# Attention's scores from two fp32r halves of each number on the two halves of PE's rows

## The chip, the cores and the metric

One core of one Trainium2 chip runs the kernel. The metric is the device time of one execution in microseconds. The kernel before takes 1648.57 us, the median of 3 runs (1647.91 to 1649.91).

## What is computed

A float32 tensor of 4 sequences of 1024 tokens, 128 features, goes through two layers in one launch: a token mix, attention, a token mix, a mixture of 8 experts (2 of them for each token) with a shared one, a recurrence, and the mixture once more. The change touches attention. Cut to what matters:

```python
q = rope((x @ w_q).reshape(B, S, 16, 8))      # 16 heads of 8 features
k = rope((x @ w_k).reshape(B, S, 4, 8))       # 4 key heads, each for 4 query heads
v = (x @ w_v).reshape(B, S, 4, 8)
scores = einsum('bhqd,bhkd->bhqk', q, k) / sqrt(8)
out = einsum('bhqk,bhkd->bhqd', softmax(scores), v) @ w_o
```

## The kernel before

Attention has three stages. `project_stage` makes q, k and v in 8 chunks of 512 tokens, rotates them and splits each q and k into PARTS = 3 numbers of bf16 whose sum is the float32 value (ACT rounds, DVE and POOL subtract: `q_split1`, `q_rest`, `q_split2`, `q_split3`). SP stores the parts in DRAM (`store_queries`, `store_keys`), as `q_split3` and `k_split3` come, and then loads the first unit (`load1`). POOL's queue holds, in order, a chunk's rotation (L486), the zeroing of the values (L489, L491), the ones in the rows for the maxima (L496) and each chunk's last split (L501).

`attention_stage` goes over U = 16 units, a unit being one sequence and one key head with its G = 4 query heads. A product of two numbers of three parts has nine terms, and each term has 8 features, so the contraction is SPLIT = 72 rows: `Units.load` brings the parts of q repeated (broadcast) and those of k, so that row by row all terms meet. Each unit is used twice:

- for the maxima (`pass1`, L724): 32 tiles of 128 queries by 1024 keys, each made by two matmuls of 512 columns into one of two PSUM tiles of two banks (`s1_ps`), from which DVE takes the row maximum (`take_maximum`, L816). 16 tiles are a half unit.
- for the weights (`scores`, L740): the scores are made once more, transposed, 128 keys by 512 queries for each of four heads, with two more rows (AUG = 74) that hold minus the maximum in two parts, so that ACT takes the exponential at once (L890). Two banks (`st_ps`) hold these scores. The product with the values (`values`, L750) is a matmul of 128 rows by 32 columns for each head, the four heads in four quarters of the columns; its 9th column sums the weights.

A half unit is 512 queries: KT = 8 steps of 128 keys. In each step PE does scores 0 and 1, the values of the step before, scores 2 and 3, and the two `pass1` tiles of the next unit, all in its program's order. After the second step the sums, which DVE copied to SBUF (`copy_sums`, L842), are turned by four transposes (`turn_sums`, L761) into a bank of their own (`small_ps`) and DVE divides them (`scale_sums`). Ahead of the fourth step the maxima are turned (`turn_maxima`, L732) into the same bank; DVE splits them (`split_maxima`), and SP moves them into the two extra rows of `q2` by DMA (`put_maxima`, L664). Semaphores carry every dependence between engines:

```python
def scores(i, n, half, kt, r):
    m = half * 32 + kt * 4 + r
    bank, ahead = score_bank(i, n, m)
    after(pe, s["exp_done"], unit(i, n) * 64 + m + 1 - ahead)
```

The first unit's maxima have no scores beside them (the prologue), and the last unit has no maxima beside it; there `score_bank` takes the banks of `s1_ps` too, four in all. SP's queue in each unit: `load1` of the unit after next, `load2` of the next, then the maxima. POOL only copies values.

## Time and profile before

| | |
|---|---|
| median of 3 runs | 1648.57 us |
| profiled execution, its span | 1649.2 us |
| PE, weight loads, DVE, ACT, POOL busy | 86%, 46%, 66%, 54%, 21% |
| first score for the maxima | 117.31 us |
| main loop of attention, clock 1.00 | 168 to 866 us |
| last copy of the sums | 900.37 us |

The profile is of one execution. Each row of a group gives engine and line, what is written and read, the count, then busy time, mean duration and idle time before it with what ended it. In the timeline a row gives start, length and how many instructions were merged. PEld is PE's weight load and PE the matmul; a matmul's length includes its way through the array, so that starts, not lengths, add up.

### The profile page before, as it was taken

The numbers are of one execution on the slowest core, as the hardware profiler recorded it, in microseconds if no ns is written. First come the engines' busy times: TensorE is split into PE (matmuls) and PEld (weight loads), VectorE is DVE, ScalarE is ACT, GpSimd is POOL, SyncE is SP. The second block draws the span as 40 slices with busy tenths as digits, with TensorE's granted clock in tenths as the row PEclk, the third lists the DMA queues.
The fourth block names the chain that finished last, engine by engine and source line by source line (L and its number), as shares of the span: only waits on it lengthen the run. The fifth ranks groups of instructions, "written<-read, shape, count | busy, mean of one in ns | idle before, by whom it ended". The sixth has DMA issues, their size and how long they took to land. (4 is left out here: it accounts for less than half of the span.)

```text
span 1649.2 us, 29123 instructions
## 1 busy us (share of the span) xinstructions
PE 1412.6 (86%) x8120; PEld 759.5 (46%) x8121; DVE 1084.7 (66%) x1904; ACT 893.7 (54%) x1989; POOL 340.2 (21%) x343
## 2 busy tenths in 40 slices
PE   4778999999999999999999675949994668769991
PEld 3431333333333333333332573539994454469991
DVE  4878888888888888888881685315553753235552
ACT  5331777777777777777778752215542522134540
POOL 1240000000000000000000104734443106724444
PEclk9885999999999999999999877969997768979996
DMA  7623011111100111111000000112122001112215
GB/s 236 244 85 94 9 37 37 36 36 36 36 15 22 36 36 36 36 36 36 12 8 1 1 1 26 54 50 63 59 61 89 27 1 43 53 53 60 61 50 159
DMA packets 65984, 85.31 MB, mean 52 GB/s; under 512 B 13794, under 2 KB 54120, under 8 KB 63232
## 3 DMA queue, kind: packets, MB, share of 16 engines
q1 hardware_dynamic: 57216, 67.59, 13.8%
q0 software_dynamic: 8704, 16.93, 2.9%
q8 instruction: 32, 0.52, 0.1%
q14 instruction: 32, 0.26, 0.1%
HBM read 51.68 MB, written 33.57 MB: 52 GB/s over the span
## 5 line engine op out<-in xcount | busy, mean ns | idle before, releaser
L816 DVE TENSOR_REDUCE attend_maxima<-attend_s 128x1 f32<-128x1024 f32 x512 | 602.8, 1219 | 100.1 <-PE attend_s L724 99.2
L890 ACT ACTIVATE attend_weights<-attend_st 128x512 f32<-128x512 f32 x992 | 538.4, 594 | 227.4 <-PE attend_st L740 227.4
L740 PE MATMUL attend_st<-mix_q,mix_k 74*128 74x512 bf16 x992 | 309.5, 386 | 0.3 <-ACT attend_weights L890 0.3
L724 PE MATMUL attend_s<-mix_k,mix_q 72*128 72x512 bf16 x1024 | 281.5, 396 | 12.8 <-SPq L63 7.9
L750 PE MATMUL attend_pv<-attend_weights,attend_v 128*32 128x512 f32 x2048 | 274.5, 608 | 0.6 <-ACT attend_weights L890 0.6
L740 PEld LDWEIGHTS attend_st<-mix_q,mix_k 74*128 74x128 bf16 x992 | 77.5, 97 | 311.1 <-ACT attend_weights L890 280.2
L1404 POOL DMA_INDIRECT results<-moe_experts_y,moe_experts_index x144 | 141.5, 983 | 198.0 <-DVE moe_experts_y L1392 192.3
L724 PEld LDWEIGHTS attend_s<-mix_k,mix_q 72*128 72x128 bf16 x1024 | 98.1, 98 | 154.4 <-DVE attend_maxima L816 31.7
L1375 DVE TENSOR_TENSOR moe_experts_hidden<-moe_experts_silu,moe_experts_up 128x352 f32<-128x352 f32 x144 | 75.1, 521 | 125.8 <-ACT moe_experts_silu L1352 120.0
L705 POOL COPY attend_v<-mix_values 128x256 f32 (+1 forms) x16 | 6.4, 402 | 699.4 <-PE attend_pv L750 697.2
L1352 ACT ACTIVATE moe_experts_silu<-moe_experts_gate 128x352 f32<-128x352 f32 x144 | 66.8, 464 | 150.6 <-PE moe_experts_up L1315 150.6
L1338 PE MATMUL moe_experts_down<-w_down,moe_experts_ht 128*128 (+1 forms) x864 | 121.0, 276 | 0.1
L1338 PEld LDWEIGHTS moe_experts_down<-w_down,moe_experts_ht 128*128 128x128 f32 (+1 forms) x864 | 107.7, 191 | 1.4 <-issue 0.5
L1180 DVE TENSOR_TENSOR moe_shared_hidden<-moe_shared_silu,moe_shared_up 128x512 f32<-128x512 f32 (+1 forms) x48 | 33.0, 686 | 89.2 <-ACT moe_shared_silu L1229 89.2
L1382 DVE TENSOR_TENSOR moe_experts_xt_lower<-moe_experts_turn,moe_experts_xt_upper 128x128 fp32r<-128x128 f32 x144 | 42.0, 291 | 67.5 <-ACT moe_experts_xt_upper L1364 61.1
L1153 POOL DMA_INDIRECT slots<-recur_moe_rows,recur_moe_slot x64 | 61.5, 960 | 101.6 <-SPq L1134 82.4
L1229 ACT ACTIVATE moe_shared_silu<-moe_shared_gate 128x512 f32<-128x512 f32 (+1 forms) x48 | 28.6, 596 | 97.4 <-PE moe_shared_up L1197 97.4
L1332 PE MATMUL moe_experts_turn<-ident,moe_experts_rows 128*128 128x128 f32 x144 | 40.6, 282 | 45.9 <-DMA moe_experts_rows<-slots 44.3
L1153 POOL DMA_INDIRECT slots<-mix_moe_rows,mix_moe_slot x64 | 61.6, 963 | 74.5 <-SPq L1134 55.3
L1326 PE MATMUL moe_experts_ht<-ident,moe_experts_hidden 128*128 128x128 f32 (+1 forms) x432 | 71.8, 275 | 3.0 <-issue 2.1
L750 PEld LDWEIGHTS attend_pv<-attend_weights,attend_v 128*32 128x32 f32 x2048 | 40.4, 108 | 68.6 <-issue 67.1
L1364 ACT ACTIVATE moe_experts_xt_upper<-moe_experts_turn 128x128 fp32r<-128x128 f32 x144 | 40.4, 280 | 54.7 <-PE moe_experts_turn L1332 54.7
(213 smaller groups left out, 1929.8 us busy)
## 6 DMA issues: line engine op xcount, KB each, us to landing
mix_q<-query_parts SPq DMA_DIRECT2D x96, 192.0 KB
slots<-filler SPq DMA_DIRECT2D x16, 585.0 KB, 16.0
moe_experts_rows<-slots SPq DMA_DIRECT2D x144, 65.0 KB, 1.8
mix_k<-key_parts SPq DMA_DIRECT2D x96, 48.0 KB
recur_both<-results SPq DMA_DIRECT2D x4, 1024.0 KB, 9.5
output_both<-results SPq DMA_DIRECT2D x4, 1024.0 KB, 9.8
query_parts<-mix_q_parts SPq DMA_DIRECT2D x24, 128.0 KB, 2.3
results<-moe_experts_y,moe_experts_index POOLq DMA_INDIRECT x144, 2.2
```

Of the source, the lines that this page charges most:

```text
L724: last = pe.matmul(s1_ps[m % 2][:, j * CH:(j + 1) * CH], q1[n % 2][:, half, r, t * P:(t + 1) * P], k1[n % 2][:, j * CH:(j + 1) * CH], star ...
L740: pe.matmul(bank, k2[n % 2][:, kt * P:(kt + 1) * P], q2[n % 2][:, half, r, :], start=True, stop=True).then_inc(s["st_full"], 1)
L750: last = pe.matmul(pv_ps[r * 32:(r + 1) * 32, :], v2[n % 2][:, kt, :], weights[kt % 2][:, r, :], start=(kt == 0), stop=(kt == KT - 1))
L816: dve.reduce_max(maxima[n % 2][:, half, m % G, m // G:m // G + 1], s1_ps[m % 2][:, :], AX.X)\
L890: act.activation(weights[kt % 2][:, r, :], score_bank(i, n, m * 4 + r)[0], ACT.Exp, scale=SCALE)\
L1153: pool.indirect_dma_start(slots[:, :], bass.IndirectOffsetOnAxis(m["slot"][c][:, n:n + 1], 0), m["rows"][c][:, n, :], None).then_inc(scatt ...
L1326: last = pe.transpose(ht_ps[0:width, h, :], hidden[(j - 1) % 2][:, first:first + width], k.ident[:, :])
L1338: last = pe.matmul(down_ps[j % 2][:, :], ht[j % 2][0:width, h, :], w["down"][0:width, ds(e, 1), h, :].rearrange("p a f -> p (a f)"), start ...
L1352: act.activation(silu[j % 2][:, :], gate_ps[j % 2][:, :], ACT.Silu).then_inc(s["silu_done"], 1)
L1375: dve.tensor_tensor(hidden[j % 2][:, :], silu[j % 2][:, :], up_ps[j % 2][:, :], ALU.mult)\
L1382: dve.tensor_tensor(xt_lower[q][:, :], turn_ps[:, :], xt_upper[q][:, :].bitcast(F32), ALU.subtract)\
L1404: pool.indirect_dma_start(results[:, :], bass.IndirectOffsetOnAxis(index[j][:, :], 0), y[j][:, :], None, bounds_check=B * T * CHOICES - 1, ...
```

## The change

q and k are split into two numbers (PARTS = 2), kept as float32 in DRAM and SBUF and multiplied as fp32r, so that the contraction is 32 rows (34 with the maxima). Each operand stands twice in SBUF, at partitions 0 and 64 (SIDE). A tile for the maxima is made by two matmuls, one on each half of the rows, one for each half of the keys; scores of even r are on the lower half, odd r on the upper (`place`). In a step PE now does a maxima tile, scores 0 and 1, a maxima tile, scores 2 and 3, and the values of the step before. The scores have three banks (BANKS) instead of two, in the last unit too; `small_ps` is gone, and the turned sums and maxima go into a free tile of `s1_ps` (after 4 and 8 tiles: SUMS, MAXIMA), for which `slot` shifts the order of the two tiles. ACT copies the sums instead of DVE, behind the exponentials of the first step. The third part's rest and split are gone from the project stage, SP waits for `q_split2` and `k_split2` there, and POOL sets 12 blocks of 2 rows (of q1, k1 to 0, of k2 to 1) behind the first split instead of two blocks of 10 rows. A unit has 28 DMAs instead of 16.

```diff
-PARTS = 3
+PARTS = 2
 SPLIT = PARTS * PARTS * HD
 AUG = SPLIT + 2
+SIDE = 64
+PAIRS = G // 2
+ROWS = SIDE + AUG
...
+    LOADS1, LOADS2 = 8, 12
...
+        self.qd = k.nc.dram_tensor("query_halves", qd.shape, F32).ap()
+        self.kd = k.nc.dram_tensor("key_halves", kd.shape, F32).ap()
+        self.q_parts = [k.sb(f"q_parts{c}", [P, PARTS, CH], ctx=ctx) for c in range(self.BUFFERS)]
+        self.k_parts = k.sb("k_parts", [P, PARTS, CH], ctx=ctx)
...
+        self.q1 = [k.sb(f"q1{j}", [ROWS, 2, G, CH], F32R, ctx) for j in range(2)]
+        self.k1 = [k.sb(f"k1{j}", [ROWS, CH], F32R, ctx) for j in range(2)]
+        self.q2 = [k.sb(f"q2{j}", [ROWS, 2, G // PAIRS, CH], F32R, ctx) for j in range(2)]
+        self.k2 = [k.sb(f"k2{j}", [ROWS, T], F32R, ctx) for j in range(2)]
...
+    def load1(self, sp, u, j):
...
+        for side in range(2):
+            for a in range(PARTS):
+                rows = slice(side * SIDE + a * HD * PARTS, side * SIDE + (a + 1) * HD * PARTS)
+                sp.dma_start(self.k1[j][rows, :].bitcast(F32),
+                             unit_k[:, :, :, side * CH:(side + 1) * CH].rearrange("u d i t -> (u d i) t"))\
+                  .then_inc(self.q1_in[j], 16)
+                sp.dma_start(self.q1[j][rows, :, :, :].bitcast(F32),
+                             unit_q[:, :, a, :, :, :].rearrange("u d (b h) r t -> (u d) b (h r t)", b=1)
+                             .to_broadcast([HD, PARTS, G * T])).then_inc(self.q1_in[j], 16)
...
+    def load2(self, sp, u, j):
...
+        for side in range(2):
+            pair = slice(side * PAIRS, (side + 1) * PAIRS)
+            for a in range(PARTS):
+                rows = slice(side * SIDE + a * HD * PARTS, side * SIDE + (a + 1) * HD * PARTS)
+                sp.dma_start(self.k2[j][rows, :].bitcast(F32), unit_k.rearrange("u d i t -> (u d i) t"))\
+                  .then_inc(self.q2_in[j], 16)
+                for half in range(2):
+                    sp.dma_start(self.q2[j][rows, half, :, :].bitcast(F32),
+                                 unit_q[:, :, a, half:half + 1, pair, :].rearrange("u d h r t -> (u d) h (r t)")
+                                 .to_broadcast([HD, PARTS, PAIRS * CH])).then_inc(self.q2_in[j], 16)
...
-                    pool.wait_ge(s["q_rotated"], 2)
-                    for j, k2 in enumerate(units.k2):
-                        pool.memset(k2[64:AUG, :], 1.0).then_inc(s["ones_set"], 1)
-                        pool.wait_ge(s["ones_set"], j + 1)
                 if n > 0:
                     c, parts = (n - 1) % 2, q_parts[(n - 1) % QB]
-                    pool.wait_ge(s["q_split2"], n)
-                    pool.tensor_tensor(parts[:, 2, :], rest[c][:, :], parts[:, 1, :], ALU.subtract)\
-                        .then_inc(s["q_split3"], 1)
+                    pool.wait_ge(s["q_split1"], n)
+                    pool.tensor_tensor(parts[:, 1, :].bitcast(F32R), rot[c][:, :], parts[:, 0, :], ALU.subtract)\
+                        .then_inc(s["q_split2"], 1)
+                if n == 1:
+                    pool.wait_ge(s["q_split2"], 1)
+                    pool.wait_ge(s["q_rotated"], 2)
+                    fixed = ((units.k2, 1.0), (units.k1, 0.0), (units.q1, 0.0))
+                    fixed = [(tile, number, side) for tiles, number in fixed for tile in tiles for side in range(2)]
+                    for c, (tile, number, side) in enumerate(fixed):
+                        rows = tile[side * SIDE + SPLIT:side * SIDE + AUG]
+                        pool.memset(rows.bitcast(F32), number).then_inc(s["rows_set"], 1)
+                        pool.wait_ge(s["rows_set"], c + 1)
...
-        st_ps = [k.ps(f"st{j}", [P, CH], ctx) for j in range(2)]
+        st_ps = [k.ps(f"st{j}", [P, CH], ctx) for j in range(BANKS)]
         pv_ps = k.ps("pv", [P, CH], ctx)
-        small_ps = k.ps("small", [P, HT, G, VW], ctx)
-        small_flat = small_ps[:, :, :, :].rearrange("p t g v -> p (t g v)")
+        sums_flat, maxima_flat = s1_ps[0][:, 0:CH], s1_ps[1][0:G * HT, 0:P]
+        sums_ps = sums_flat.rearrange("p (t g v) -> p t g v", t=HT, g=G)
...
+        def place(r):
+            return slice(r % 2 * SIDE, r % 2 * SIDE + AUG), r // 2
+        def head(r):
+            return r % 2 * PAIRS + r // 2
+        def slot(m):
+            return (m + (SUMS <= m < MAXIMA)) % 2
...
+            def fill(n, half, m, into):
                 t, r = m // G, m % G
-                for j in range(2):
-                    last = pe.matmul(s1_ps[m % 2][:, j * CH:(j + 1) * CH], q1[n % 2][:, half, r, t * P:(t + 1) * P],
-                                     k1[n % 2][:, j * CH:(j + 1) * CH], start=True, stop=True)
+                for side in range(2):
+                    rows = slice(side * SIDE, side * SIDE + AUG)
...
+            def pass1(i, n, half, m, before):
+                tiles = unit(i, n) * 32 + half * TILES
+                if m == SUMS + 1 and before:
+                    after(pe, s["o_scaled"], unit(i, n - 1) * 2 + half)
+                elif m == MAXIMA + 1:
+                    pe.wait_ge(s["m_split"], nth(unit(i, n - 1) * 2 + half + 2))
+                elif m in (SUMS, MAXIMA):
+                    pe.wait_ge(s["s1_max"], nth(tiles + m))
+                else:
+                    pe.wait_ge(s["s1_max"], nth(tiles + m - 1))
+                fill(n, half, m, s1_ps[slot(m)])
+            def turn_maxima(i, n, half):
+                pe.wait_ge(s["s1_max"], nth(unit(i, n) * 32 + (half + 1) * TILES))
+                pe.transpose(maxima_flat, maxima[n % 2][:, half, :, :, :].rearrange("p a g t -> p (a g t)"),
                              k.ident[:, :]).then_inc(s["m_turned"], 1)
...
             def scores(i, n, half, kt, r):
-                m = half * 32 + kt * 4 + r
-                bank, ahead = score_bank(i, n, m)
-                after(pe, s["exp_done"], unit(i, n) * 64 + m + 1 - ahead)
-                pe.matmul(bank, k2[n % 2][:, kt * P:(kt + 1) * P],
-                          q2[n % 2][:, half, r, :], start=True, stop=True).then_inc(s["st_full"], 1)
+                m = kt * 4 + r
+                rows, g = place(r)
+                back = (1, 0, 2)[m] if m < BANKS else BANKS - m - 1
+                after(pe, s["exp_done"], unit(i, n) * 64 + half * 32 - back)
+                pe.matmul(st_ps[m % BANKS][:, :], k2[n % 2][rows, kt * P:(kt + 1) * P],
+                          q2[n % 2][rows, half, g, :], start=True, stop=True).then_inc(s["st_full"], 1)
...
-                    last = pe.matmul(pv_ps[r * 32:(r + 1) * 32, :], v2[n % 2][:, kt, :], weights[kt % 2][:, r, :],
+                    last = pe.matmul(pv_ps[head(r) * 32:(head(r) + 1) * 32, :], v2[n % 2][:, kt, :], weights[kt % 2][:, r, :],
                                      start=(kt == 0), stop=(kt == KT - 1))
...
             def turn_sums(halves):
                 pe.wait_ge(s["o_copied"], nth(halves))
-                pe.wait_ge(s["m_split"], nth(halves + 1 if not isinstance(halves, int) else min(halves + 1, 2 * U)))
                 after(pe, s["o_scaled"], halves - 1)
                 for t in range(HT):
-                    last = pe.transpose(small_flat[:, t * P:(t + 1) * P], o_sb[:, t * P:(t + 1) * P], k.ident[:, :])
+                    last = pe.transpose(sums_flat[:, t * P:(t + 1) * P], o_sb[:, t * P:(t + 1) * P], k.ident[:, :])
                 last.then_inc(s["o_turned"], 1)
...
+                tiles = unit(i, n + 1) * 32 + half * TILES
...
+                    if more:
+                        pass1(i, n + 1, half, 2 * kt, before)
                     scores(i, n, half, kt, 0)
                     scores(i, n, half, kt, 1)
...
+                    scores(i, n, half, kt, 2)
+                    scores(i, n, half, kt, 3)
                     if kt:
                         values(i, n, half, kt - 1)
                     elif before:
                         values(i, *before, KT - 1)
-                    if not more and not all_first:
-                        pe.wait_ge(s["s1_max"], nth(U * 32))
-                    if not all_first:
-                        scores(i, n, half, kt, 2)
-                        scores(i, n, half, kt, 3)
-                    if more:
-                        pass1(i, n + 1, half, 2 * kt)
-                        pass1(i, n + 1, half, 2 * kt + 1)
-                    if kt == 1 and before:
+                    if 2 * kt + 2 == SUMS and before:
+                        pe.wait_ge(s["s1_max"], nth(tiles + SUMS - 1 if more else U * 32))
                         turn_sums(u * 2 + half)
+                    if 2 * kt + 2 == MAXIMA and (more or not half):
+                        pe.wait_ge(s["s1_max"], nth(tiles + MAXIMA - 1 if more else U * 32))
+                        if half == 0:
+                            turn_maxima(i, n, 1)
+                        else:
+                            turn_maxima(i, n + 1, 0)
...
+                for m in range(TILES):
+                    if half and m == MAXIMA + 1:
+                        pe.wait_ge(s["s1_max"], nth(TILES + MAXIMA))
+                        turn_maxima(0, 0, 0)
+                        pe.wait_ge(s["m_split"], nth(1))
+                    elif half or m > 1:
+                        pe.wait_ge(s["s1_max"], nth(half * TILES + m - 1))
+                    fill(0, half, m, s1_ps[m % 2])
...
+            def take_maximum(i, n, half, m, from_ps):
+                t, r = m // G, m % G
+                dve.wait_ge(s["s1_full"], nth(unit(i, n) * 32 + half * TILES + m + 1))
+                dve.reduce_max(maxima[n % 2][:, half, r % 2, r // 2, t:t + 1], from_ps[:, :], AX.X)\
                    .then_inc(s["s1_max"], 1)
...
+                for m in range(TILES):
+                    if m == SUMS and before:
                         scale_sums(i, *before)
-                    if m == 9:
+                    if m == MAXIMA:
                         if half == 0:
                             split_maxima(i, n, 1)
                         elif more:
                             split_maxima(i, n + 1, 0)
+                    if more:
+                        take_maximum(i, n + 1, half, m, s1_ps[slot(m)])
...
+            def copy_sums(halves):
+                act.wait_ge(s["pv_done"], nth(halves * KT))
+                after(act, s["o_turned"], halves - 1)
+                act.activation(o_sb[:, :], pv_ps[:, :], ACT.Copy).then_inc(s["o_copied"], 1)
...
-                        act.activation(weights[kt % 2][:, r, :], score_bank(i, n, m * 4 + r)[0], ACT.Exp, scale=SCALE)\
+                        act.activation(weights[kt % 2][:, r, :], st_ps[(kt * 4 + r) % BANKS][:, :], ACT.Exp, scale=SCALE)\
                            .then_inc(s["exp_done"], 1)
+                    if kt == 0 and before:
+                        copy_sums(u * 2 + half)
             run(act, half_unit)
+            copy_sums(2 * U)
```

## Rows read from the trace of the kernel before

**Rows 1.** The page, busy time by engine: us, share of the span, instructions.
```profile
span 1649.2 us, 29123 instructions
PE 1412.6 (86%) x8120; PEld 759.5 (46%) x8121; DVE 1084.7 (66%) x1904; ACT 893.7 (54%) x1989; POOL 340.2 (21%) x343
```
**Rows 2.** The page, costliest groups: busy, mean ns, idle before and its releaser.
```profile
L816 DVE TENSOR_REDUCE attend_maxima<-attend_s 128x1 f32<-128x1024 f32 x512 | 602.8, 1219 | 100.1 <-PE attend_s L724 99.2
L890 ACT ACTIVATE attend_weights<-attend_st 128x512 f32<-128x512 f32 x992 | 538.4, 594 | 227.4 <-PE attend_st L740 227.4
```
**Rows 3.** Busy time by stretch, then granted clock, DMA share, GB/s: prologue, main loop.
```profile
117.00:156.00 39.00, 33.82 (x67) 4.78 (x67) 37.58 (x34) 1.06 (x2) 0.27 (x1) 0.50 0.31 88
168.00:866.00 698.00, 698.00 (x3951) 220.15 (x3949) 601.85 (x623) 515.80 (x952) 5.63 (x14) 1.00 0.10 29
```
**Rows 4.** The waits of the whole span: us in total, times, longest.
```profile
PEld attend_st L740 <- ACT attend_weights L890: 280.2, 464, 1.2
DVE attend_maxima L816 <- PE attend_s L724: 99.2, 182, 3.0
```
**Rows 5.** Timeline of one step in the main loop: start, us, engine, line.
```profile
405.28 0.13 PEld L740 LDWEIGHTS attend_st<-mix_q,mix_k 74*128 74x128 bf16 x2 [0.84 <-ACT attend_weights L890]
405.71 1.08 ACT L890 ACTIVATE attend_weights<-attend_st 128x512 f32<-128x512 f32 x2 [0.45 <-PE attend_st L740]
405.73 1.03 PE L724 MATMUL attend_s<-mix_k,mix_q 72*128 72x512 bf16 x4
406.36 2.35 DVE L816 TENSOR_REDUCE attend_maxima<-attend_s 128x1 f32<-128x1024 f32 x2 [0.59 <-PE attend_s L724]
...
406.85 0.10 PEld L740 LDWEIGHTS attend_st<-mix_q,mix_k 74*128 74x128 bf16 x1 [0.37 <-ACT attend_weights L890]
...
407.17 0.16 PEld L750 LDWEIGHTS attend_pv<-attend_weights,attend_v 128*32 128x32 f32 x8 [0.23 <-issue]
...
408.17 0.11 PEld L740 LDWEIGHTS attend_st<-mix_q,mix_k 74*128 74x128 bf16 x2 [0.84 <-ACT attend_weights L890]
```
**Rows 6.** Timeline of DVE: copies of the sums, two in the loop, the last ones.
```profile
396.65 0.68 DVE L842 COPY attend_o_sb<-attend_pv 128x512 f32<-128x512 f32 x1
...
420.17 0.68 DVE L842 COPY attend_o_sb<-attend_pv 128x512 f32<-128x512 f32 x1
...
866.98 0.68 DVE L842 COPY attend_o_sb<-attend_pv 128x512 f32<-128x512 f32 x1
...
900.37 0.69 DVE L842 COPY attend_o_sb<-attend_pv 128x512 f32<-128x512 f32 x1 [12.77 <-PE attend_pv L750]
```
**Rows 7.** Timeline of an expert: the second and sixth fp32r matmul of 352 columns.
```profile
1199.88 0.33 PE L1312 MATMUL moe_experts_gate<-w_gate,moe_experts_xt_upper 128*128 x1
...
1200.53 0.32 PE L1315 MATMUL moe_experts_up<-mix_upper_up,moe_experts_xt_lower 128*128 x1
```
**Rows 8.** Timeline of the recurrence: products behind a wait, weights of four bytes.
```profile
1321.11 0.49 PE L1580 MATMUL recur_out<-w_out,recur_state 128*128 128x128 f32 x2 [0.40 <-DVE recur_state L1551]
...
1321.43 0.39 PE L1581 MATMUL recur_out<-recur_skip,recur_xt 128*128 128x128 f32 x2
...
1321.66 0.39 PE L1580 MATMUL recur_out<-w_out,recur_state 128*128 128x128 f32 x2
```
**Rows 9.** Timeline of the main loop: the sums' four transposes.
```profile
400.38 0.60 PE L761 MATMUL attend_small<-ident,attend_o_sb 128*128 128x128 f32 x4
```
**Rows 10.** Timeline of the project stage: POOL's memsets.
```profile
71.57 3.51 POOL L489 MEMSET mix_values<- 128x4096 f32 x1
...
78.45 1.98 POOL L496 MEMSET mix_k<- 10x1024 bf16 x2
```
**Rows 11.** Timeline of the end of the project stage: stores, first load, first score.
```profile
100.06 3.02 SPq L417 DMA_DIRECT2D key_parts<-mix_k_parts  x4
...
105.52 0.41 SPq L400 DMA_DIRECT2D mix_k<-key_parts  x1
...
117.31 1.89 PE L724 MATMUL attend_s<-mix_k,mix_q 72*128 72x512 bf16 x4 [7.95 <-SPq L63]
```

158 lines of the change are left out of this document (50 added, 108 removed).

## The prediction

> **What bounds the kernel now.** The page comes first. PE is busy 86% of the 1649.2 us span [rows 1], but matmuls are pipelined, so that is no proof that it works at its peak. Of the costliest groups two belong to attention's inner loop: the row maxima (L816, 512 reductions, 1.22 us each) and the exponentials (L890, 594 ns each) [rows 2]. By stage, 168 to 866 us is one unchanging stretch at granted clock 1.00, in which PE shows 698 of 698 us, DVE 601.9 and ACT 515.8 [rows 3]. So attention's main loop is nearly half of the span, and no engine but PE is full there.
>
> The list of waits says what kind of full it is: PE's weight loads for the transposed scores (L740) waited 280.2 us in 464 waits for the exponentials, while the maxima waited only 99.2 us for PE [rows 4]. The timeline of one step of 128 keys (kt) gives the loop [rows 5]. Transposed score 0 is loaded at 405.28; ACT starts on it at 405.71; scores 0 and 1 and then four matmuls for the maxima follow each other; but score 3 can't be loaded before 406.85, because there are two banks for scores and the second exponential of the pair (405.71 + 1.08 = 406.79) has to free one. Then the four value products at 407.17, and at 408.17 the next step. One step is 408.17 - 405.28 = 2.89 us, and it is a closed chain: 0.43 (score 0 until ACT) + 1.08 (two exponentials) + 0.06 (release) + 0.32 (score 3 and the switch to the value products) + 1.00 (value products until the next load) = 2.89. Neither PE's columns nor DVE sets it: PE idles in it for ACT, and DVE has two reductions of 2.35 us together. Eight steps are 23.1 us; the copies of the sums, one a half unit, are 23.52 us apart (396.65, 420.17) [rows 6], so 0.4 us a half unit is for the transposes. There are 29 such periods up to 866.98. The last unit, without maxima, takes 900.37 - 866.98 = 33.4 us for two halves, with four score banks; four exponentials at 0.49 (1.08 less 0.59) are 1.97 us a step, so that ACT is the bound there.
>
> **The change, part by part.** I call the pair of matmuls that fills one tile for the maxima P, and the transposed scores S0 to S3; after the change PE's order in a step is P, S0, S1, P, S2, S3, values. Each P is two matmuls on opposite halves of the rows, and so are S0 and S1, S2 and S3.
>
> *What goes from the chain.* With three score banks S3 waits for the exponential of S0 of its own step, not of S1: one exponential less, 1.08 becomes 0.59 + 0.06 of release: -0.49.
>
> *What comes into it.* P now stands ahead of S0. It starts after the value products. S0 is on the same half of the rows as P's first matmul, so it starts when that one has streamed. Three prices are needed.
> (a) Streaming 512 columns in fp32r. Bf16 takes 0.217 ((1.03 - 0.38)/3, the L724 row of [rows 5]). The experts' fp32r matmuls of 352 columns start 0.16 apart (1199.88 to 1200.53 in four steps, [rows 7]), 1.1 times the bf16 rate; for 512 columns that is between 0.217 and 0.237. I take 0.23.
> (b) A weight load that nothing hides. In bf16 it is about 0.01: S0 and S1 take 405.28 to 405.73, 0.45 for two. For four-byte weights of 128 columns the first two products after a wait take 1321.11 to 1321.43, 0.32, the next two 0.23 (1321.43 to 1321.66) [rows 8]: 0.10 exposed. Bounds 0.01 and 0.10 (the rows have no load on half of the rows); I take 0.10, the row with the same bytes and columns. It is paid twice in the chain: for P's first matmul, behind the switch, and for S3, whose load carries the wait for ACT. S0's own load lies under P's streaming, as the loads of the experts' steady rows do.
> (c) Whether the two matmuls of a pair overlap. The trace has no matmuls on halves of the rows. It has the four value products on quarters of the columns: four products of fp32, 512 columns, two passes each, from 407.17 to 408.17. One after another, at four times the columns each, they would take 3.5 us. So parts of the array do work side by side here; I take it for halves of the rows too. Bounds: P costs 0.23 or 0.46 ahead of S0.
>
> The new chain: P's load 0.10 + its streaming 0.23 + S0 until ACT 0.42 + exponential and release 0.65 + S3's load 0.10, streaming 0.23, switch 0.09 + values 1.00 = 2.82. (0.09 is 0.32 less 0.22 and 0.01.) The rest fits: S0, S1, P, S2 stream until 1.0 after the step's start, S3's release is at 1.40; ACT's four exponentials need 1.97; DVE's two reductions 2.35. So 2.82 against 2.89: halving PE's columns buys nothing by itself, because PE's columns weren't the bound; the chain gains 0.49 and loses P (0.33) and S3's load (0.09).
>
> *Around the steps.* Both transposes now stand between values and P. For the sums: load 0.10, four products 0.11 apart ((0.60 - 0.27)/3, [rows 9]), and a switch of 0.09 back to halves: 0.63. For the maxima 0.01 + 0.11 + 0.09 = 0.21, and P behind it waits 0.06 for DVE's seventh tile. Together 0.9 a half unit against 0.4 now. What shares the banks is hidden: scaling the sums (0.25 + 0.29) and splitting the maxima (0.27 + 0.28) hold DVE and the odd P, but that P has 0.4 us before S3's release. The copy of the sums moves to ACT behind the first step's exponentials, where ACT idles 0.75 before the next S0; it leaves DVE, which isn't late. A half unit is 8 x 2.82 + 0.9 = 23.46 against 23.52: over 29 periods -2 us.
>
> *The last unit.* Three banks instead of four: S0's load 0.10 + 0.42 + 0.65 + 0.42 + 1.00 = 2.59 a step where ACT's 1.97 was the bound; 16 steps and the transposes: 42.4 against 33.4, +9 us.
>
> *Project stage.* Removed are one DVE, one ACT pass a chunk. Added are POOL's twelve memsets on two partitions each where two stood, all between the second and the third rotation. Rates: 4096 fp32 took 3.51, 1024 bf16 0.99 each (1.98 for two) [rows 10]. A memset's time goes by elements per partition, as these two rows (128 and 10 partitions) have it. Four of 4096, four of 1024, four of 512: 14.0 + 3.9 + 2.1 = 20 us, against 2. Behind them in POOL's queue are all further rotations; DVE and PE run two chunks ahead and then stand. POOL then needs about 2.6 a chunk (two passes, 1.3 each). From the end of the memsets at about 100 the fourth query split comes at 107.5 and the key split at 108; SP, which stores in order, writes the keys until 111 (now 100.06 to 103.1), and starts the first unit's loads 2.4 later, at 113.5 (now 105.52 [rows 11]), eight DMAs instead of six: 118.3. Data of the last lands some 4 us later. Now PE's first score is at 117.31; I put it at 123: +6, bounds +2 (POOL faster on few partitions) and +12.
> In the prologue the tenth tile of the second half waits for the split maxima, and DVE for its fill at half clock: +1. The clock is 0.50 there [rows 3] and rises in the loop; the stretch until then has shorter steps than now: -1.
> *DMAs.* 28 a unit where 16 were, 1.9 MB where 1.4. SP needs about 12 us of a unit's 47 and the maxima's rows are wanted 11 us after they are split; hidden, and if that cover were gone each half unit would wait some 2 us.
>
> Sum: -2 + 9 + 6 + 1 - 1 = +13, from the execution's 1649.2 us: 1662 (the median of the runs, 1648.6, is the same within 0.04%).
>
> **The rivals.**
> 1. *Cheaper loads: faster.* If a load on a half of the rows is exposed for 0.01 and fp32r streams at 0.22, the step is 2.62, the half unit 21.9, -48 in the loop; the last unit +7; with the rest -35: 1614. For it: bf16's exposed load; against: rows 8, where width and columns are those of the change. It decides from a step below 2.765 us, where loop and additions cancel.
> 2. *The halves don't overlap.* P costs 0.46 ahead of S0, S0 to S2 queue up to 1.7, S3 follows: 3.05 a step, 25.3 a half unit, +52; 1716. For it: no row shows it for rows; against: the value products on columns.
> 3. *S0's load isn't hidden under P on the same half.* Another 0.10: 2.92 a step, +23 to the forecast: 1686. Against it: within full-height matmuls the loads are hidden in [rows 5, 7]. The Trainium skill (TensorE: Matmul & The Clock Gate, "The mechanism" and "What overlaps and what doesn't") says that a load is drawn ahead of running matmuls where its row group differs, and lists that as the only case of overlap; by that rule this rival would hold, and the rule is at odds with rows 7, whose loads are on the same rows and cost nothing.
> The same page gives 4 ns between the starts of matmuls on different row groups; by that rule rival 2 would be out, and no row here shows it.
> 4. *The clock stays at half.* Through the prologue it is granted at 0.50, and at 1.00 from 168 us [rows 3]. If matmuls of 34 rows don't raise it, three streamings and the values double, 4.4 a step, about 2010. Against: the value products, which raised it between 156 and 168 us, stay as they are.
>
> **How the numbers follow.** Forecast 0.48, own range 1647 to 1677 (fp32r rate, the memsets); rival 1 0.30, rival 2 0.11, rival 3 0.08, rival 4 0.03. The range 1612 to 1700 leaves out rivals 2 and 4 and the low end of rival 1. About 0.2% (3.3 us) is what a measurement can tell from no change: faster 0.32 (rival 1 and the lowest edge of the forecast), same 0.09, slower 0.59.
>
> **What would show it.** A step of 2.8 us in the timeline, with PE waiting for the exponentials before S3 and some 0.3 between values and S0; copies of the sums 23.5 apart; pairs of matmuls starting 0.1 or less apart; steps of 2.6 after the last maxima; POOL's memsets ending near 100 us and the first score near 123. A step of 2.6 or 3.05 proves the forecast wrong, to either side.

## The result and the profile after

The changed kernel took 1724.65 us in the median of four runs (1702.60 to 1731.77), the kernel before 1648.24 beside it; the ratio is 1.037 (95% interval 1.034 to 1.040): slower, and by more than the forecast of 1662 and its range up to 1700. The ratios here leave out runs more than 1.5% above a kernel's fastest, though the long runs of this kernel come from its own granted clock, so the range of all runs is given as well. The profiled run is the fastest of the four: 1702.6 us, span 1700.4, mean granted clock 0.884.

The page after, the two groups that answer to [rows 1] and [rows 2]: both engines do the same work as before, and PE's busy time hardly fell.

```profile
span 1700.4 us, 29480 instructions
PE 1398.3 (82%) x8120; PEld 808.4 (48%) x8121; DVE 1064.7 (63%) x1862; ACT 883.3 (52%) x2011; POOL 356.3 (21%) x353
...
L913 ACT ACTIVATE attend_weights<-attend_st 128x512 f32<-128x512 f32 x1024 | 529.2, 602 | 266.2 <-PE attend_st L766 265.1
L842 DVE TENSOR_REDUCE attend_maxima<-attend_s 128x1 f32<-128x1024 f32 x512 | 600.7, 1217 | 92.5 <-PE attend_s L736 92.3
```

One step of the main loop after, as [rows 5]; start and length in us, engine, line. P is L736, S0 to S3 are L766, the value products L776.

```profile
500.25 0.51 PE L736 MATMUL attend_s<-mix_k,mix_q 34*128 34x512 f32 x2
500.35 0.19 PEld L766 LDWEIGHTS attend_st<-mix_q,mix_k 34*128 34x128 f32 x2
500.58 0.40 PE L766 MATMUL attend_st<-mix_q,mix_k 34*128 34x512 f32 x2
...
500.81 0.39 PE L736 MATMUL attend_s<-mix_k,mix_q 34*128 34x512 f32 x2
...
501.00 2.07 ACT L913 ACTIVATE attend_weights<-attend_st 128x512 f32<-128x512 f32 x4 [0.77 <-PE attend_st L766]
501.04 0.39 PE L766 MATMUL attend_st<-mix_q,mix_k 34*128 34x512 f32 x1
501.65 0.18 PEld L766 LDWEIGHTS attend_st<-mix_q,mix_k 34*128 34x128 f32 x1 [0.66 <-ACT attend_weights L913]
...
502.08 1.07 PE L776 MATMUL attend_pv<-attend_weights,attend_v 128*32 128x512 f32 x8
...
503.08 0.50 PE L736 MATMUL attend_s<-mix_k,mix_q 34*128 34x512 f32 x2
```

The step is 503.08 - 500.25 = 2.83 us; 2.82 was forecast. Pair after pair starts 0.23 apart (500.58, 500.81, 501.04), so the two matmuls of a pair share their 0.23, and S0's weights load at 500.35 under P, on the same rows as P's first matmul, without showing. Copies of the sums, now on ACT, are 23.48 apart (23.52 before, [rows 6]):

```profile
488.24 0.60 ACT L903 ACTIVATE attend_o_sb<-attend_pv 128x512 f32<-128x512 f32 x1
...
511.72 0.60 ACT L903 ACTIVATE attend_o_sb<-attend_pv 128x512 f32<-128x512 f32 x1
```

So the main loop did what was said, and the 51 us came elsewhere. Busy time by stretch with the granted clock (the number after the engines), as [rows 3]: prologue, the loop's first half units, the rest of the loop, the last unit.

```profile
128.00:167.00 39.00, 26.46 (x71) 10.02 (x72) 37.40 (x35) 0.35 (x2) 0.00 (x0) 0.50 0.41 119
167.00:204.00 37.00, 37.00 (x133) 13.57 (x130) 21.01 (x20) 18.54 (x36) 0.00 (x0) 0.50 0.24 53
230.00:888.00 658.00, 613.76 (x3724) 236.04 (x3723) 551.13 (x558) 479.83 (x925) 5.61 (x14) 1.00 0.17 40
890.00:951.00 61.00, 56.17 (x193) 15.35 (x185) 1.65 (x6) 29.76 (x58) 0.00 (x0) 0.53 0.00 1
```

Before, the clock was at 1.00 from 167 us until behind the last unit. Now it is at 0.50 until 210.0, and again from 889.3 but for 3.4 us. In the last unit one step at either level, by the starts of its value products and of S3:

```profile
893.46 0.50 PE L766 MATMUL attend_st<-mix_q,mix_k 34*128 34x512 f32 x1 [0.47 <-ACT attend_weights L913]
...
896.13 0.79 PE L766 MATMUL attend_st<-mix_q,mix_k 34*128 34x512 f32 x1 [0.51 <-ACT attend_weights L913]
...
913.67 1.94 PE L776 MATMUL attend_pv<-attend_weights,attend_v 128*32 128x512 f32 x8
...
917.79 1.08 PE L776 MATMUL attend_pv<-attend_weights,attend_v 128*32 128x512 f32 x4
```

At 1.00 the step was 2.67 us, at 0.50 it is 4.12. The project stage is the third place:

```profile
79.90 6.38 POOL L524 MEMSET mix_k<- 2x1024 f32 x8
86.34 14.26 POOL L524 MEMSET mix_q<- 2x4096 f32 x4
...
87.80 5.80 DVE L534 TENSOR_SCALAR mix_attended<-x,mean,rstd 128x128 f32<-128x128 f32 x4
...
118.87 0.68 SPq L410 DMA_DIRECT2D mix_q<-query_halves  x1
...
127.84 1.22 PE L736 MATMUL attend_s<-mix_k,mix_q 34*128 34x512 f32 x4 [4.66 <-DMA mix_q<-query_halves]
```

The memsets end at 100.6 as worked out, PE stands behind them, and its clock is at 0.50 from 94.0 to 107.7. The last of the first unit's eight loads is issued by 119.55, and the first score comes at 127.84 (117.31 in [rows 11]), released by one of these loads.

| part | before | after | difference | forecast |
|---|---|---|---|---|
| first score | 117.3 | 127.8 | +10.5 | +6 |
| first score to first exponential | 38.3 | 38.8 | +0.5 | +1 |
| then to the second copy of the sums | 52.9 | 63.4 | +10.5 | -1 |
| 28 further half units | 658.5 | 657.5 | -1.0 | -2 |
| last unit (last two copies) | 33.4 | 63.6 | +30.2 | +9 |
| rest | 748.8 | 749.2 | +0.4 | 0 |

### The profile page after: what moved, and what is told of

Its sections match the earlier page's. It is cut to its first block and busy times, and to the rows that moved or that the text cites. A ratio compares the mean times of both kernels' runs of the same rounds, so it can differ in the third digit from the quotient of the medians.

```text
span 1700.4 us, 29480 instructions
## 1 busy us (share of the span) xinstructions
PE 1398.3 (82%) x8120; PEld 808.4 (48%) x8121; DVE 1064.7 (63%) x1862; ACT 883.3 (52%) x2011; POOL 356.3 (21%) x353
## 5 line engine op out<-in xcount | busy, mean ns | idle before, releaser
L913 ACT ACTIVATE attend_weights<-attend_st 128x512 f32<-128x512 f32 x1024 | 529.2, 602 | 266.2 <-PE attend_st L766 265.1
L766 PE MATMUL attend_st<-mix_q,mix_k 34*128 34x512 f32 x1024 | 333.5, 443 | 44.7 <-ACT attend_weights L913 44.7
L776 PE MATMUL attend_pv<-attend_weights,attend_v 128*32 128x512 f32 x2048 | 293.0, 647 | 0.0
L736 PE MATMUL attend_s<-mix_k,mix_q 34*128 34x512 f32 x1024 | 251.7, 488 | 23.1 <-DVE attend_maxima L842 11.0
L766 PEld LDWEIGHTS attend_st<-mix_q,mix_k 34*128 34x128 f32 x1024 | 149.7, 196 | 179.9 <-ACT attend_weights L913 153.6
L736 PEld LDWEIGHTS attend_s<-mix_k,mix_q 34*128 34x128 f32 x1024 | 101.1, 194 | 237.7 <-issue 125.2
L1364 PEld LDWEIGHTS moe_experts_down<-w_down,moe_experts_ht 128*128 128x128 f32 (+1 forms) x864 | 107.7, 191 | 1.4 <-issue 0.5
L776 PEld LDWEIGHTS attend_pv<-attend_weights,attend_v 128*32 128x32 f32 x2048 | 41.5, 111 | 67.1 <-issue 42.5
```

The source lines that it names most:

```text
L736: last = pe.matmul(into[:, side * CH:(side + 1) * CH], q1[n % 2][rows, half, head(r), t * P:(t + 1) * P], k1[n % 2][rows, :], start=True, ...
L766: pe.matmul(st_ps[m % BANKS][:, :], k2[n % 2][rows, kt * P:(kt + 1) * P], q2[n % 2][rows, half, g, :], start=True, stop=True).then_inc(s[" ...
L776: last = pe.matmul(pv_ps[head(r) * 32:(head(r) + 1) * 32, :], v2[n % 2][:, kt, :], weights[kt % 2][:, r, :], start=(kt == 0), stop=(kt == ...
L913: act.activation(weights[kt % 2][:, r, :], st_ps[(kt * 4 + r) % BANKS][:, :], ACT.Exp, scale=SCALE)\
L1364: last = pe.matmul(down_ps[j % 2][:, :], ht[j % 2][0:width, h, :], w["down"][0:width, ds(e, 1), h, :].rearrange("p a f -> p (a f)"), start ...
```

## The experiments

All are edits of the changed kernel, shown shortened. "Cold" is a granted clock of 0.50 (1.2 GHz), "hot" 1.00.

| kernel | runs, us | ratio to before (95%) | cold at the loop's start until | last unit |
|---|---|---|---|---|
| changed | 1702.6 to 1731.8 | 1.037 (1.034-1.040) | 210.0 | 63.6 |
| order_undone | 1650.0 to 1671.3 | 1.005 (1.000-1.010) | 272.6 | 62.4 |
| two_banks | 1850.4 to 1917.1 | 1.129 (1.121-1.136) | 380.3 | 71.7 |
| tail_banks | 1672.4 to 1727.1 | - | 210.5 | 33.9 |
| tail_full_height | 1680.1, 1707.2 | - | 283.4 | 42.4 |
| tail_half_rows | 1704.9, 1727.2 | 1.040 (1.032-1.048) | 283.0 | 62.1 |
| prologue_filler | 1724.9 to 1836.4 | 1.047 (1.044-1.049) | 232.7 | 63.6 |
| prologue_doubled | 1736.8 to 1763.1 | 1.053 (1.051-1.055) | 292.6 | 62.0 |
| prologue_burst | 1746.0 to 1781.9 | 1.071 (1.066-1.076) | 168.4, 175.2 to 325.4 | 62.1 |
| memsets_spread | 1697.3 to 1735.9 | 1.030 (1.027-1.032) | 204.9 | 63.9 |
| order_tail_rows | 1604.8 to 1666.8 | 0.973 (0.971-0.975) | 328.2 | 33.9 |
| all_four | 1594.8 to 1667.9 | 0.979 (0.974-0.985) | 150.4 | 33.9 |
| step_filler_full_2 | 1727.7 to 1768.6 | 1.048 (1.046-1.050) | 151.8 | 33.9 |
| step_filler_half_2 | 1610.7 to 1628.4 | 0.981 (0.975-0.986) | 155.7, 162.5 to 200.1 | 33.9 |
| step_filler_full_1 | 1609.7 to 1686.1 | 0.980 (0.974-0.986) | 156.3, 163.2 to 350.9 | 33.9 |
| changed_step_filler | 1686.8 to 1717.1 | 1.040 (1.039-1.042) | 211.5 | 60.8 |
| step0_filled | 1595.2 to 1598.9 | 0.967 (0.966-0.969) | 155.5 | 33.9 |
| changed_step0_filled | 1693.1 to 1695.5 | 1.027 (1.025-1.028) | 162.1 | 65.7 |
| first_half_filled | 1598.8 to 1710.5 | 0.969 (0.968-0.970) | 156.5 | 33.9 |

The last two columns are of the profiled run; "-" stands where too few runs were left for a ratio. For all_four, step_filler_half_2 and step_filler_full_1 the intervals leave open whether the kernel is faster by more than 2%.

**The chain of the step.** Two runs test its terms: P put behind the score tiles, and two banks for three.

```
-  pass1(2*kt); scores(0); scores(1); pass1(2*kt + 1); scores(2); scores(3)
+  scores(0); scores(1); pass1(2*kt); scores(2); pass1(2*kt + 1); scores(3)   # order_undone
-  BANKS = 3
+  BANKS = 2                                                                # two_banks
```

> The changed kernel with one part undone: in each step PE issues S0, S1, P, S2, P, S3 (each pair P for the maxima behind the score tiles that it stood ahead of), with the halves, fp32r and three banks left as they are. In the changed kernel's trace a step of the main loop is 2.83 us, of which P's 0.33 (0.10 load, 0.23 streaming) stands between the value products and S0. Theory (the chain as forecast): that 0.33 goes and S0's own load of 0.10 becomes exposed: 2.60 a step, half units of about 21.6 us instead of 23.47, over 29 periods -54 us; with the first halves and the last unit unchanged some 1650 against the 1703 of the changed kernel's profiled run, 1.00 of the kernel before. Rival 1: P behind S1 and S2 waits for DVE, and S3 behind it: then nothing is won, a step stays at 2.8. Rival 2: with the order changed DVE (two reductions, 2.35 us) sets the step: 2.4 to 2.5, half units below 20.5. What I expect of the granted clock: unchanged, half speed until about 200 us and in the last unit.

> The changed kernel with two banks for the transposed scores instead of three, all else as it is (P ahead of S0). Theory (the third bank took one exponential out of the chain, and P ahead of S0 ate that gain): S3 waits for the exponential of S1 again, a step grows by 0.49 to 3.32 us, the half unit to 27.4, +114 us in the main loop's 29 periods; with the last unit's 16 steps +8; about 1825. Rival (the third bank is worth nothing, as PE is full with its columns or with DVE's reductions): the step stays at 2.83 and the time within 10 us of the changed kernel's.

A step of order_undone, PE's matmuls:

```profile
500.54 0.50 PE L766 MATMUL attend_st<-mix_q,mix_k 34*128 34x512 f32 x2
500.88 0.40 PE L736 MATMUL attend_s<-mix_k,mix_q 34*128 34x512 f32 x2
...
501.72 0.50 PE L766 MATMUL attend_st<-mix_q,mix_k 34*128 34x512 f32 x1
502.15 1.06 PE L776 MATMUL attend_pv<-attend_weights,attend_v 128*32 128x512 f32 x8
503.15 0.50 PE L766 MATMUL attend_st<-mix_q,mix_k 34*128 34x512 f32 x2
```

Its step is 2.61, its half unit 21.72 (expected 2.60 and 21.6); two_banks has half units of 27.38 (expected 27.4). P ahead of S0 costs 0.22 net a step and the third bank gains 0.49 ((27.38 - 23.47)/8): both terms of the chain hold. What wasn't expected is in the start: cold half units of 33.9 us until 272.6, and in two_banks of 41.2 until 380.3, with another cold stretch at 875.2 for 37.5 us.

**The last unit.** A fourth bank, then a filler in the changed kernel's own chain.

```
+  bank = s1_ps[1][:, CH:T] if last unit and m % 4 == 3 else st_ps[...]     # tail_banks
   scores(i, n, half, kt, 2)
+  pe.matmul(s1_ps[0][:, CH:CH + 128], k.ident, k.x[:, 0:1, :])             # tail_full_height
+  pe.matmul(s1_ps[0][:, CH:T], q1[1][34 rows], k1[1][34 rows])             # tail_half_rows
   scores(i, n, half, kt, 3)
```

> The changed kernel with a fourth score bank in the last unit alone (the second half of a bank pair for the maxima, which is free there), as the kernel before had four. In the changed kernel the last unit takes 63.6 us at granted clock 0.50, 4.13 a step; before 33.4 at 1.00. Theory A (the clock falls there because PE waits for the exponentials in a chain with three banks): with four banks PE runs ahead of ACT, the clock stays at 1.00 and the last unit takes about 34 us, -30 us. Theory B (the clock falls because matmuls on halves of the rows don't hold it once the maxima's are gone, whatever the banks): the clock still falls at about 890 us; the step is then set by PE at half clock (four value products 2.0, scores 0.9, loads and switches 0.3): 3.2 to 3.4, the last unit 52 to 55 us, -9 to -12 us. Theory C (banks play no part, the chain at half clock is what it is): 63 us, no change.

> The changed kernel (three score banks in the last unit) with added work: in each of the last unit's 16 steps, between S2 and S3, one product with 128 rows of weights and 128 fp32 columns, into half a bank that nobody reads. At full clock it streams for some 0.2 us while PE waits for the exponential that frees S3's bank (1.0 us of wait in the step at full clock). The run with a fourth bank kept the clock at 1.00 there; this asks whether it was the pace of PE's work or something else about the banks. Theory A (the clock falls when PE waits for some 1 us of each 2.6 us step, whatever is on it): filling a part of the wait holds the clock at 1.00, the last unit takes the 42.4 us that I forecast, or up to 45 if the filler pushes S3, instead of 63.6: -19 to -21 us. Theory B (what counts is the height, 34 rows): here it holds too, but not in the run with 34 rows of weights. Theory C (a filler this small is too little): the clock falls as before, and the unit takes 64 to 68.

> As the run with the full-height filler, but the filler is one fp32r product with 34 rows of weights and 512 columns, the same 0.2 us of streaming. Theory A (pace): the clock is held at 1.00 as with the full-height filler, last unit 42 to 45 us. Theory B (height): it falls at about 890 us as in the changed kernel, 64 us or more.

Windows in the last unit of each, columns as above, and for the two fillers their matmul (L809) in one step at clock 1.00; tail_banks first:

```profile
890.00:920.00 30.00, 29.75 (x173) 9.86 (x173) 1.66 (x6) 28.57 (x58) 0.00 (x0) 1.00 0.01 2
```

tail_full_height:

```profile
921.33 0.49 PE L809 MATMUL attend_s<-x,ident 128*128 128x128 f32 x2
...
920.00:950.00 30.00, 28.93 (x163) 10.76 (x159) 1.10 (x4) 23.12 (x46) 0.00 (x0) 1.00 0.01 2
```

tail_half_rows:

```profile
919.62 0.73 PE L766 MATMUL attend_st<-mix_q,mix_k 34*128 34x512 f32 x3
...
919.96 0.39 PE L809 MATMUL attend_s<-mix_k,mix_q 34*128 34x512 f32 x1
...
920.00:950.00 30.00, 27.57 (x100) 7.60 (x96) 1.11 (x4) 15.12 (x29) 0.00 (x0) 0.52 0.01 1
```

Two things held the clock: a faster chain (the value products, 128 rows high, come every 2.0 us instead of every 2.7), or 0.2 us more of full-height work in the slow chain. The filler on 34 rows didn't hold it. But it is no exact counterpart: it is on the other half of the rows from S2 and ends with it, at 920.35 (919.62 + 0.73 and 919.96 + 0.39), so it adds no time in which PE works, where the full-height filler stands alone behind S2; and the number types differ (fp32r and fp32). So these two runs don't separate height from busy time. With the clock held, three banks cost 42.4 us, exactly the forecast's +9; the other 21 were the clock.

**The project stage.** Memsets moved to where POOL is idle, later (in order_tail_rows, below) taken from POOL altogether.

```
+  set_rows(q1[0]) ahead of the loop, k1 behind chunk 1, k2 behind 2 and 3   # memsets_spread
+  q1[1] on POOL in the attention stage, load1(1) on SP behind it
```

> The changed kernel with POOL's memsets of the spare rows moved: the values' and the first queries' ahead of the first rotation, where POOL is idle until 70.9 us; the keys' two or four at a time behind the next three chunks; the second queries' two into attention's first stretch, where POOL is idle, with the second unit's loads behind them on SP. In the changed kernel they hold POOL from 79.9 to 100.6, PE stands, the clock falls to 0.50 at 94.0 for 13.7 us and the first score starts at 127.8 instead of 117.3. Theory A (the memsets' block and the clock that falls with it are the 10.5 us): project shows no idle PE at 90 to 105, the granted clock stays at 1.00 there, the first score comes at 117 to 119, -9 to -11 us. Theory B (the eight loads that SP issues instead of six, and the DMAs of twice the width, are most of it): the first score no earlier than 122.

```profile
62.09 12.46 DVE L544 TENSOR_SCALAR mix_attended<-x,mean,rstd 128x128 f32<-128x128 f32 x12 [0.53 <-PEq L237]
...
66.02 7.10 POOL L507 MEMSET mix_q<- 2x4096 f32 x2
```

First score at 122.2, half of what was hoped, and by that number alone theory B could stand. The lines show another reason: beside POOL's memsets twelve normalisations on DVE took 12.46 us, where in the changed kernel the first eight took 2.14 and the next four 1.11. The same is seen there at 87.80, four in 5.80. The Trainium skill (SBUF — State Buffer, "SBUF: two separate sides") says that DVE and POOL share one pair of ports as an exclusive lock, so that a DVE instruction in a mode that uses both of its port pairs stands for the whole of a POOL instruction that came first; these rows agree. A memset costs not only POOL's queue but also such passes on DVE beside it.

**The cold start.** Three ways to put work into the prologue.

```
   fill(0, half, m, s1_ps[m % 2])
+  pe.matmul(st_ps[2][:, 0:256], k.ident, k.x[:, 0:2, :])                   # prologue_filler
+  the same fill three times more, if half and m >= 4                       # prologue_doubled
+  6 x pe.matmul(st_ps[2][:, 0:256], ident as bf16), if half and m >= 8      # prologue_burst
```

> The changed kernel with added work: in attention's prologue, behind each of the 32 pairs of matmuls that fill a tile for the maxima, one product of 128 rows by 128 columns with 256 fp32 columns into a score bank that nobody reads until it is written anew. It takes PE 0.46 us at half clock where PE waits for DVE's 1.22 us reductions. The question is why the first half units take 37.7 and 25.7 us (first exponential to first copy of the sums, and to the next) where the kernel before took 29.4 and 23.5: the granted clock is 0.50 until 210 us instead of 167. Theory A (the clock stays down for want of work in the array: the prologue's pairs on 34 rows are too little, and the loop's first steps too): the filler makes it rise in the prologue already, the first half unit takes 24 to 25 us, the second 23.5, and the time falls by 13 to 16 us. Theory B (the clock rises only with what comes in the loop, the value products): nothing changes before 166 us and the time stays within 1 us. Theory C: filler and pairs delay DVE's fills: the prologue grows by up to 5 us.

> The changed kernel with added work: in attention's prologue the last 12 of the 32 tiles for the maxima are computed four times over (the same pairs of matmuls on halves of the rows, back to back, the same result), so that PE streams without a gap ahead of the main loop. The filler of the run before (one fp32 product a tile, each with a weight load in the open) left the clock at 0.50 all through the prologue and it rose 43 us after the first exponential, as in the changed kernel. Theory A (it rises where PE streams column after column without gaps): at four pairs a tile, 1.8 us at half clock, the clock rises within the 12 tiles, the rest cost nothing (0.9 us a tile against DVE's 1.2), and the first half unit takes 24.2 us instead of 37.7, the second 23.5 instead of 25.7: -16 us, of which up to 7 are lost on the tiles computed before it rises: -9 to -15 in the profiled run. Theory B (matmuls on 34 rows don't raise it, only the 128 rows of the value products do): prologue +7 us, no gain: the first exponential at about 174, the clock again 40 us later. The timed runs tell too: the changed kernel's times spread over 29 us, and if that spread is the length of the cold stretch it should go by theory A.

> The changed kernel with added work: behind each of the last 8 tiles for the maxima in attention's prologue six bf16 products of 128 rows of weights (the identity's bits) and 256 columns, back to back, into a score bank that nobody reads. Four times the pairs on halves of the rows (prologue_doubled) streamed nearly without a gap at 160 to 172 us and left the granted clock at 0.50; in the last unit a full-height product held the clock where one of 34 rows and the same duration didn't. Theory (what raises the clock is dense work on all 128 rows, what the change took out of the array by splitting it over halves of 34 rows): the clock rises before the first exponential, at a cost of up to 4 us for the tiles until then; the first half unit takes 24.2 us instead of 37.7 or more, the second 23.5: the profiled run -12 to -16 us against 1700.4, and the 29 us of spread between runs goes, as far as it is the length of the cold stretch (the last unit's 63.6 us stays). Rival (the clock at the start rises by the value products and by chance of timing alone): prologue +4, cold stretch as long as before.

The first two left the clock down. prologue_filler's price was also misjudged: each product took 1.15 us at half clock, its weight load in the open included, not 0.46, and the prologue grew by 23 us. Two of its four runs took 1836, 111 us above the other two, with mean clocks of 0.81 against 0.88. The dense full-height bf16 products raised it. Busy time alone isn't the reason, as a window of prologue_doubled shows beside those of prologue_burst (its own first):

```profile
160.00:172.00 12.00, 10.84 (x51) 7.78 (x52) 7.38 (x9) 0.00 (x0) 0.00 (x0) 0.50 0.01 3
...
155.00:167.00 12.00, 11.32 (x43) 5.28 (x42) 7.37 (x8) 0.00 (x0) 0.00 (x0) 0.50 0.01 1
167.00:175.00 8.00, 7.87 (x44) 4.00 (x46) 7.29 (x7) 3.45 (x8) 0.00 (x0) 0.91 0.23 59
175.00:204.00 29.00, 28.95 (x107) 10.26 (x101) 15.64 (x15) 13.03 (x26) 0.00 (x0) 0.50 0.24 53
```

PE shows 10.84 and 11.32 of 12 us. Height and number type went together in this pair of runs; which of them counts wasn't tried apart. The clock rose at 168.4 and fell at 175.2, 3.6 us after the first exponential, for 150 us, which made four half units of 37.3. My theory was half right. Next came all three cures together, without and with the burst:

> Three changes together on the changed kernel: the order S0, S1, P, S2, P, S3 (step 2.60 by its run, half units 21.72), the fourth bank in the last unit (33.9 us by its run), and the twelve memsets of spare rows taken from POOL: SP loads these rows by DMA from two small constants ahead of the project stage's work. When POOL's memsets were moved forward the DVE's passes beside them were held up (twelve normalisations took 12.5 us instead of 3.3, first projection 74.3 instead of 65.8 us) and the first score came at 122.2. Theory (what memsets cost, they cost through POOL's queue and DVE beside it): without them the first score comes at 115 to 118 as before the change (117.3). Rival (SP's twelve more DMAs, 0.4 us each, and the wider loads are as late): 120 or later. With the cold start of order_undone (two halves of 33.9) the span is 1700 - 10 - 49 (28 x 1.75) - 30 + 4 = about 1615; by how long the clock stays at 0.50 at the start it may be up to 40 more.

> As order_tail_rows, with the burst of full-height products in the last 8 tiles of the prologue as well. If the burst raises the clock: first half units of 22 us, the last unit 33.9, first score 115 to 118, 1590 to 1600 us in every run, ratio to the kernel before about 0.967. If it doesn't: as order_tail_rows plus 4 us.

The first score is at 114.8, 13 us earlier, with the same eight wide loads, so theory B of memsets_spread is out and the memsets were the whole of the project stage's delay against the kernel before. The rest of the forecast holds where the clock does: all_four's fastest run is 1594.8. But its six runs reach to 1667.9: the clock still falls in some.

Then fillers in every step, ahead of the pairs for the maxima:

> The run all_four (order, fourth bank in the last unit, rows by DMA, burst) with added work in every step of the main loop: one bf16 product of 128 rows of weights and 256 columns (0.11 us at full clock, 0.21 at half) ahead of each of the two pairs for the maxima, into the bank that the pair then overwrites. all_four took 1594.8 to 1667.9 us in six runs. Theory (the loop's share of full-height work is what the clock hangs on): the clock stays at 1.00 from the burst on in every run; the spread falls to a few us. Price: PE's matmuls between S0 and S3 grow by 0.21 to about 1.2 us, against S3's release 1.17 after the step's start: 0 to 0.15 a step, half units 21.7 to 22.9, so 1595 to 1628, all runs within 5 us. Rival (the falls come from the chip at random, whatever the array does): the spread stays at 50 us or more.

> As step_filler_full_2, but the two fillers are fp32r products of 34 rows of weights and 256 columns, of the same 0.11 us. Theory (full-height work): spread and cold stretches as in all_four, times of 1595 to 1670 plus the same price in the step. Rival (pace of PE's work, whatever its height): the clock holds as with the full-height fillers.

> As step_filler_full_2 with one filler a step instead of two, ahead of the first pair for the maxima. Theory: price at most 0.1 a step, half units 21.7 to 22.1; the clock holds more often than in all_four but perhaps not in every run: spread between those two.

> The changed kernel as it stands with two such full-height fillers in every step of the main loop, both ahead of the second pair for the maxima (behind S1), nothing else changed. Price: S2 ends 1.2 us after the step's start instead of 1.0, S3's release is at 1.40: none, half units 23.47. Theory: the cold stretch at the start, 85 us in the changed kernel's profiled run and up to 157 in others, becomes as short as before the change (till about 170 to 180 us), -12 us against the profiled run and -25 against the median; the last unit (no fillers there) stays at 62 to 64 us; 1685 to 1695 in every run. Rival: no shorter, 1700 to 1732 as measured.

step_filler_full_2: 1727.7 to 1768.6, hot from the burst on in the profiled run, but half units of 26.2 (+4.5; my price of at most 1.2 was wrong, since the filler also delays P for DVE). step_filler_half_2: 1610.7 to 1628.4, half units 21.8, cold again at 162.5 for 37.5 us. step_filler_full_1: 1609.7 to 1686.1, cold at 163.2 for 188. changed_step_filler: 1686.8 to 1717.1, cold until 211.5, as unfilled. By the runs' mean granted clocks three of four kept it with two full-height fillers a step, three of five with one, none of four with the 34-row ones and one of all_four's six. That leans to full-height work, but the counts are small, and the 34-row fillers, too, start together with a pair P:

```profile
404.13 0.28 PE L757 MATMUL attend_s<-mix_k,mix_q 34*128 34x256 f32 x1
404.13 0.51 PE L739 MATMUL attend_s<-mix_k,mix_q 34*128 34x512 f32 x2
```

So fillers in the steps settle nothing. The falls at 162 to 175 all come within 4 us after the first exponential. There a hole stands: the very first step has no value products of a step before it.

```
   elif before: values(i, *before, KT - 1)
+  else: 8 x pe.matmul(pv_ps[:, 0:256], ident as bf16)      # step0_filled, changed_step0_filled
```

> The run all_four with eight full-height bf16 products of 256 columns (0.85 us at full clock) at the place in the main loop's very first step where every later step has its four value products, into the value products' bank, which the first of them overwrites. Theory (the hole in the first step lets the clock that the burst raised fall in some runs): the clock holds from the burst on in all runs; every one takes 1594 to 1598 us, ratio 0.967; all_four took 1594.8 to 1667.9. Rival (the falls have another cause): the spread stays at 50 us or more.

> The changed kernel in its own order, with the burst in the prologue and the first step filled, nothing else. With the burst alone the clock rose at 168.4, fell at 175.2 and stayed down for 150 us: 1746 to 1782. Theory: it holds, the first exponential comes at about 171, the first half unit takes 24.2 and all others 23.5; last unit 64 us as before: 1690 to 1694 in every run. Rival: as the burst alone.

> As step0_filled, and with one such product ahead of each pair for the maxima in the first half unit alone (16 of them; where they stood in every step the half unit took 26.2 instead of 21.7 us, and three of four runs kept the clock). Theory (the first half unit as a whole is too thin, not the first step alone): it holds in all runs where step0_filled doesn't; price up to 4.5 us: 1597 to 1603. If step0_filled holds in all its runs, this one is 4 us slower for nothing.

changed_step0_filled, windows:

```profile
167.00:175.00 8.00, 7.68 (x48) 3.85 (x47) 6.93 (x7) 4.33 (x9) 0.00 (x0) 1.00 0.43 94
175.00:204.00 29.00, 26.76 (x162) 10.07 (x163) 23.98 (x24) 21.05 (x41) 0.00 (x0) 1.00 0.19 44
```

Less than 1 us of products in the hole, and the changed kernel's four runs lie within 2.3 us (29.2 unfilled, 36 with the burst alone), though the burst costs its prologue 2 us; step0_filled's five runs lie within 3.8 (73 in all_four). first_half_filled took 1598.8 to 1602.4 in five runs and 1710.5 in a sixth. So the hole is a cause, shown on both orders, but not the only one: the sixth run fell all the same, and what set it off is open, as is why the lengths of the cold stretches differ from run to run. The hole was filled with full-height products only; lower ones, or a mere delay, weren't tried.

**A kernel that beats both.** step0_filled: 1596.7 us in the median, 0.967 (0.966 to 0.969) of the kernel before. It keeps the halves and three banks, puts P back behind the score tiles, uses a fourth bank in the last unit, loads the spare rows by DMA, and has a burst of products (48 in the last eight prologue tiles, 8 in the first step) that compute nothing.

## Why the forecast failed

- *The chain of the step: right.* 2.83 for 2.82, and each term by a run of its own: third bank -0.49, P ahead of S0 worth 0.22 net of S0's own load. Halving PE's columns has no run of its own; with two banks and P behind the score tiles the half unit would be 27.38 - 1.75 = 25.6 us (worked out), not below the 23.5 of before, so that it bought nothing, as said.
- *Rivals 1, 2 and 3: out.* P to S0 takes 0.33 (500.25 to 500.58), the 0.10 and 0.23 that I took, and the pairs behind are 0.23 apart, S0 and S1 among them. The two matmuls of a pair start within 0.01 us of each other in the trace, in line with the 4 ns quoted in rival 2. The rule of the Trainium skill in rival 3 (TensorE: Matmul & The Clock Gate, "What overlaps and what doesn't"), that a load overlaps with running matmuls only where the row group differs, is contradicted by the load at 500.35. The other section named there, "The mechanism", has a second case that the prediction left out, a load into the background weight buffer, and with that case the load agrees.
- *Last unit, +9: the step that failed.* The step at full clock was 2.67 for 2.59; tail_full_height shows the 42.4 that I had. I took the clock of before for granted there. The missing 21 us are the clock at 0.50, 4.12 a step.
- *The stretch at the loop's start, -1: failed.* +10.5 in the profiled run. I wrote that the clock "rises in the loop" and let rival 4 be all or nothing (0.03, "three streamings and the values double"). It came true in parts: each cold half unit costs 13.8 us (37.3 less 23.5), and how many there are differs by run. The mean clocks of the other runs fit: spans of 1700.4, 1715.9 and 1729.6 us with means of 0.884, 0.873 and 0.863 are 394, 436 and 474 us at half clock (worked out), so 15.5 us more time go with some 41 us more of it and 29.2 with some 79, and a cold half unit has 13.8 for 37.3. That is the 22 us between the profiled run and the median, and nearly all of the 29 us of spread; with the first step filled the spread is 2.3.
- *Project stage, +6: the mechanism right, the size too small* (+10.5). The memsets ended as said, and the loads were issued by 119.55 where I had 118.3. The term that was mis-sized is the landing: the first score waited for the query halves' DMA until 127.84, 8.3 us after the last issue, where I had "some 4 us" (7.8 in order_tail_rows, with the same loads); why it takes that long is open. The 1.2 us ahead of the loads may come from PE's clock (0.50 from 94.0 to 107.7) or from DVE's normalisations; that wasn't tried.
- *Prologue, transposes, DMAs: right* within 1 us.
- *The argument that failed in words:* "the value products, which raised it between 156 and 168 us, stay as they are". They stayed. What went is what stood beside them: before, eight matmuls 72 and 74 rows high in a step (8 x 0.217 = 1.7 us of its 2.89), now three pairs and two single ones of 34 rows (5 x 0.23 = 1.15 of 2.83). That their height or number type counts, beside PE's busy time, is shown in the prologue only; the last unit doesn't separate these, and nothing was tried on the kernel before.

With the clock held the forecast would have been near: changed_step0_filled's 1694.8, less 21 to 23 us for the last unit, less up to 4.5 in the project stage, is 1667 to 1674 (worked out, not run) against 1662.

## What to carry to other kernels

Before a change thins out TensorE's work, go through every stretch in which its chain waits for another engine, and price each at both clock levels (here 2.67 and 4.12 us a step in the last unit); the loop itself may be safe while its first step and its tail are not. If repeated runs of one kernel spread by more than 1%, compare their mean granted clock before anything else. And the place on the queue can be worth more than the columns: the pair put ahead of the chain cost 51 us over the loop (29 x 1.75).
